# A decoder layer on one core: statistics of x moved, places of two groups joined, scatters spread, gated sum moved to TensorE

**Profiler page.** How to read it: one execution, slowest core, us unless ns; L and a number is a source line. 1 busy time by engine, 2 the same in 40 slices (tenths; PEclk the granted TensorE clock), 3 DMA queues, 4 the chain that set the end, 5 groups by cost and what they waited for, 6 DMA issues and landing times. The chain is left out here.

```text
span 495.3 us, 5891 instructions
## 1 busy us (share of the span) xinstructions
PE 337.0 (68%) x1697; PEld 225.6 (46%) x1697; DVE 305.9 (62%) x874; ACT 260.0 (52%) x458; POOL 239.5 (48%) x289
## 2 busy tenths in 40 slices
PE   1317557859897799969969779842447789999000
PEld 1103223336464465646546556640337756777000
DVE  1478999856999899999993544375136112212294
ACT  3645645558787797768517555621224354342150
POOL 4235756434654665354562230427725335546284
PEclk9999965759999899999889897985558899999655
DMA  4999200000000000000000000101110222110432
GB/s 93 313 241 344 78 1 1 0 0 1 0 2 0 2 1 2 0 2 0 1 22 4 0 0 1 64 1 37 49 43 31 71 64 78 48 52 18 121 85 64
DMA packets 29475, 23.97 MB, mean 48 GB/s; under 512 B 5448, under 2 KB 23943, under 8 KB 29440
## 3 DMA queue, kind: packets, MB, share of 16 engines
q1 hardware_dynamic: 27048, 19.50, 14.1%
q0 software_dynamic: 2304, 4.04, 2.5%
q10 hardware_dynamic: 88, 0.03, 0.0%
HBM read 13.73 MB, written 10.52 MB: 49 GB/s over the span
## 5 line engine op out<-in xcount | busy, mean ns | idle before, releaser
L1043 POOL TENSOR_TENSOR yD<-yD,hc 128x512 f32<-128x512 f32 x64 | 84.4, 1318 | 93.8 <-DVE hc L529 86.2
L1368 PE MATMUL bank<-yD,w 128*128 128x512 f32 x128 | 74.2, 664 | 15.9 <-ACT hid L1180 15.1
L494 DVE TENSOR_TENSOR_SCAN h<-a,bank 128x512 f32<-128x512 f32 x64 | 77.8, 1215 | 1.1 <-DVE bank L481 0.4
L1377 PE MATMUL bank<-w,hid 128*128 128x128 f32 x512 | 74.3, 292 | 0.5 <-DVE lg L610 0.5
L1377 PEld LDWEIGHTS bank<-w,hid 128*128 128x128 f32 x512 | 68.2, 204 | 10.1 <-issue 7.5
L1359 PE MATMUL bank<-rows,selid 99*128 99x512 bf16 x128 | 48.1, 463 | 32.9 <-DVE hc L529 30.9
L1104 POOL DMA_INDIRECT y_rows<-yslot,dest x40 | 38.9, 973 | 39.0 <-DVE yslot L852 22.5
L1180 ACT ACTIVATE hid<-bank,cols 128x512 f32<-128x512 f32 x64 | 43.4, 683 | 17.4 <-PE bank L1368 8.8
L481 DVE TENSOR_TENSOR bank<-bank,u 128x512 f32<-128x512 f32 x64 | 43.7, 683 | 13.1 <-PE bank L1359 12.9
L1031 POOL DMA_INDIRECT slots_in<-xrow,posu x32 | 32.4, 1012 | 33.1 <-DVE locs L674 16.3
L1359 PEld LDWEIGHTS bank<-rows,selid 99*128 99x128 bf16 x128 | 12.8, 107 | 77.8 <-DVE hc L529 57.7
(11 more groups left out here) (227 smaller groups left out, 606.4 us busy)
## 6 DMA issues: line engine op xcount, KB each, us to landing
slots_in<-yslot SPq DMA_DIRECT2D x10, 258.0 KB, 4.7
xe_tok<-slots_in SPq DMA_DIRECT2D x8, 258.0 KB
y_rows<-yslot SPq DMA_DIRECT2D x8, 256.0 KB, 4.5
x_tok<-in_x_dram SPq DMA_DIRECT2D x4, 256.0 KB, 4.7
w<-in_L_attn_up_w_dram SPq DMA_DIRECT2D x1, 1024.0 KB
yD<-y_rows SPq DMA_DIRECT2D x4, 256.0 KB, 4.7
xT<-y_rows SPq DMA_DIRECT2D x4, 256.0 KB, 5.3
out_dram<-acc SPq DMA_DIRECT2D x4, 256.0 KB, 2.3
```

Of the source, the lines that this page charges most:

```text
L494: ins = v.tensor_tensor_scan(state_of(k), decay_of(k).rearrange("p j n -> p (j n)"), drive_of(k), 0.0, ALU.mult, ALU.add)
L1043: pool.tensor_tensor(grp(yD, g), grp(yD, g), read_of(k), ALU.add).then_inc(summed, 1)
L1368: pe.matmul(bank[UP_BANKS[f % 2]][:, 0:width(g)], w1[:, e, f * P:(f + 1) * P], grp(yD, g), start=True, stop=True).then_inc(up_ps, 1)
L1377: ins = pe.matmul(bank[DOWN_BANK][:, j * P:(j + 1) * P], hid[:, m % 2, f, j * P:(j + 1) * P], w2[:, e, f, :], start=(f == 0), stop=(f == F ...
```

**Starting point.**

- median of three runs: 496.25 us (494.74 to 496.56)
- the profiled execution's own time: 497.08 us
- its span in the trace: 495.3 us
- mean granted clock of TensorE: 0.858 of full
- busy, share of the span: TensorE: 337.0 us, 68%
- VectorE: 305.9 us, 62%
- ScalarE: 260.0 us, 52%
- GpSimd: 239.5 us, 48%

**Modification.**

- **Statistics of x.** The loads of quads 1 to 3 of x move up in SP's queue, behind the six small weights and ahead of the `affine` rows. VectorE takes the statistics of quad 0 in slot -16 and of the other twelve tiles in slot -15, and GpSimd takes one root over twelve columns there. Before, each quad's statistics and root stood 16 slots ahead of its group's scan.
- **Bound.** The product and the maximum in `bound_drive` become one instruction, `tensor_tensor_reduce`.
- **Places.** Group 0 no longer does its own one-hots, counts, places and gates; group 1's steps 18 to 22 do them for tiles 0 to 7 at once. Eight first choices are then sent in the slots from 75 on, two in each.
- **Scatters.** Group 2's four firsts are sent two per slot (86, 87). The twelve seconds are sent in three parts: tiles 0 and 1 in slot 88, 2 to 9 in slot 90, 10 and 11 in slot 95.
- **Gated sum.** ScalarE writes, three in each expert's turn, 24 diagonal matrices with the gates of quads 1 to 3 (`spread_gates`, in the space of the decays). TensorE adds `acc` (by the identity) and the gated rows (by these diagonals) in three banks, `sum_rows`; VectorE takes the statistics of quads 1 to 3 from there and does quad 0 itself. ScalarE normalizes quads 0 to 2, VectorE multiplies and adds, and does quad 3 as before; GpSimd has only the roots.
- **Last experts.** The last expert's up and the one before's down are done in halves, alternating.

```diff
+def counted(g):
+
+    return range(0, START[2]) if g == 1 else tiles_of(g)
+
+
+def count_at(k, step):
+
+    g = att_at(k, step)
+    return None if g == 0 else g
...
+SECONDS_PARTS = {SECONDS_SLOT + 1: range(0, 2), SECONDS_SLOT + 3: range(2, 10), FIRSTS_SLOT + 9: range(10, 12)}
 
 
 def places_at(k):
 
     return G - 2 if k == FIRSTS_SLOT else next(
-        (g for g in range(G) if g != G - 2 and att_at(k, 21) == g), None)
+        (g for g in range(1, G) if g != G - 2 and att_at(k, 21) == g), None)
 
 
 def firsts_at(k):
 
 
     found = []
-    for g in range(G):
+    for g in range(1, G):
         first = next(s for s in range(NS * (G + 3)) if places_at(s) == g)
-        for n in range(SIZES[g]):
-            if k == first + (n // 2 if g < G - 2 else 0):
-                found.append((g, START[g] + n))
+        for n, i in enumerate(counted(g)):
+            if k == first + (n // 2 if g < G - 1 else 0):
+                found.append((g, i))
...
-                link(v.tensor_tensor(z2[:], quad(delta, g), bank[PRE_BANK][:], ALU.mult))
+                do(v.tensor_tensor_reduce(z2[:], quad(delta, g), bank[PRE_BANK][:], 1.0, 0.0, ALU.mult, ALU.max,
+                                          bound[:, g:g + 1]))
                 at["bmax", g] = n[0]
-                do(v.tensor_reduce(bound[:, g:g + 1], z2[:], AX.X, ALU.max))
...
-                if (g := pre_at(k, 0)) is not None:
-                    v.wait_ge(ld_x[g], 16)
-                    ln_stats(x_tok, quads(g), g, 0)
+                if k == PRE0:
+                    v.wait_ge(ld_x[0], 16)
+                    ln_stats(x_tok, quads(0), 0, 0)
                 if k == PRE0 + 1:
                     decays()
+                    for p in range(1, PG):
+                        v.wait_ge(ld_x[p], 16)
+                    ln_stats(x_tok, slice(GT, TILES), 1, 0)
...
-                if (g := att_at(k, 19)) is not None:
+                if (g := count_at(k, 19)) is not None:
                     choices(g)
...
-            for q in range(PG):
-                if q == 0:
-                    v.wait_ge(ld_y[0], 32)
-                    for i in range(GT):
-                        do(v.scalar_tensor_tensor(acc[:, i, :], first_y[:, i, :], g2[:, i, 0:1], acc[:, i, :],
-                                                  ALU.mult, ALU.add))
-                    v.wait_ge(dve_done, n[0])
-                for r, src in enumerate((first_y, second_y)):
-                    if q or r:
-                        v.wait_ge(weighted, GT * (2 * q + r))
-                        link(v.tensor_tensor(acc[:, quads(q), :], acc[:, quads(q), :], src[:, quads(q), :], ALU.add))
-                ln_stats(acc, quads(q), q, 4)
-                ln_center(quads(q), 2)
-                at["centered", q] = n[0]
-
+            def sum_stats(q):
+                v.wait_ge(sum_ps, q)
+                for j in range(GT):
+                    do(v.bn_stats(stats[:, q * GT + j, :], bank[q][:, j * P:(j + 1) * P]))
+                v.wait_ge(dve_done, n[0])
+                for j in range(GT):
+                    do(v.bn_aggr(mv[:, q * GT + j, :], stats[:, q * GT + j, :]))
+                v.wait_ge(dve_done, n[0])
+                at["stats", 4, q] = n[0]
+
+            def finish(q):
+                w = affine[:, 2, :].unsqueeze(1).to_broadcast([P, GT, P])
+                v.wait_ge(normed[4], q + 1)
+                link(v.tensor_tensor(acc[:, quads(q), :], acc[:, quads(q), :], w, ALU.mult))
+                link(v.tensor_tensor(acc[:, quads(q), :], acc[:, quads(q), :], x_tok[:, quads(q), :], ALU.add))
+                at["out", q] = n[0]
+
+            v.wait_ge(ld_y[0], 32)
+            for r, t in enumerate((first_y, second_y)):
+                for i in range(GT):
+                    do(v.scalar_tensor_tensor(acc[:, i, :], t[:, i, :], g2[:, i, r:r + 1], acc[:, i, :],
+                                              ALU.mult, ALU.add))
+                v.wait_ge(dve_done, n[0])
+            ln_stats(acc, quads(0), 0, 4)
+            sum_stats(1)
+            sum_stats(2)
+            finish(0)
+            sum_stats(3)
+            finish(1)
+            finish(2)
+            q = PG - 1
+            for j in range(GT):
+                i = q * GT + j
+                do(v.scalar_tensor_tensor(acc[:, i, :], bank[q][:, j * P:(j + 1) * P], mv[:, i, 0:1],
+                                          affine[:, 2, :], ALU.subtract, ALU.mult))
             v.wait_ge(rstd_done[4], PG)
-            ln_scale_add(acc, quads(PG - 1))
-            at["out"] = n[0]
+            ln_scale_add(acc, quads(q))
+            at["out", PG - 1] = n[0]
...
+            for p in range(1, PG):
+                load(x_tok[:, quads(p), :], x[quads(p)].rearrange("b t d -> t b d"), ld_x[p])
             for k, t in enumerate((ln_w, ln_b, ln_gamma, ln_beta, bv)):
                 load(affine[:, k, :], everywhere(t, P), ld_affine)
-            load(x_tok[:, quads(1), :], x[quads(1)].rearrange("b t d -> t b d"), ld_x[1])
...
-                if (g := pre_at(k, 0)) is not None:
-                    inverse_root(quads(g), g, 0)
+                if k == PRE0:
+                    inverse_root(quads(0), 0, 0)
+                if k == PRE0 + 1:
+                    inverse_root(slice(GT, TILES), 1, 0)
...
-                if k == SECONDS_SLOT + 1:
+                if k in SECONDS_PARTS:
                     pool.wait_ge(dve_done, at["seconds"])
-                    for i in range(START[G - 1]):
+                    for i in SECONDS_PARTS[k]:
                         dispatch(1, i)
...
-                sl = quads(q)
-                inverse_root(sl, q, 4)
-                if q < PG - 1:
-                    pool.wait_ge(dve_done, at["centered", q])
-                    pool.wait_ge(rstd_done[4], q + 1)
-                    pool.tensor_tensor(acc[:, sl, :], acc[:, sl, :],
-                                       rstd[:, sl].unsqueeze(2).to_broadcast([P, GT, P]), ALU.mult
-                                       ).then_inc(fin_done, 1)
-                    pool.wait_ge(fin_done, 2 * q + 1)
-                    pool.tensor_tensor(acc[:, sl, :], acc[:, sl, :], x_tok[:, sl, :], ALU.add
-                                       ).then_inc(fin_done, 1)
+                inverse_root(quads(q), q, 4)
...
+            def spread_gates(e):
+                if e == 0:
+                    act.wait_ge(dve_done, at["gates"])
+                for k in range(2 * GT + 3 * e, 2 * GT + 3 * (e + 1)):
+                    act.activation(by_gate[:, k, :], ident[:], ACT.Copy, scale=g2[:, k // 2, k % 2:k % 2 + 1]
+                                   ).then_inc(diag_done, 1)
...
-            act.wait_ge(dve_done, at["gates"])
-            for q in range(PG):
-                act.wait_ge(ld_y[q], 32)
-                for r, t in enumerate((first_y, second_y)):
-                    for i in range(q * GT, (q + 1) * GT) if q or r else ():
-                        act.activation(t[:, i, :], t[:, i, :], ACT.Copy, scale=g2[:, i, r:r + 1]
-                                       ).then_inc(weighted, 1)
+                spread_gates(e)
+
+            for q in range(PG - 1):
+                act.wait_ge(rstd_done[4], q + 1)
+                for j in range(GT):
+                    i = q * GT + j
+                    src = bank[q][:, j * P:(j + 1) * P] if q else acc[:, i, :]
+                    ins = act.activation(acc[:, i, :], src, ACT.Identity, bias=nmr[:, i:i + 1], scale=rstd[:, i:i + 1])
+                ins.then_inc(normed[4], 1)
...
             turn_expert(0)
-            for e in range(E2):
+            for e in range(E2 - 1):
                 expert_up(e)
-                if e + 1 < E2:
-                    turn_expert(e + 1)
+                turn_expert(e + 1)
                 if e:
                     expert_down(e - 1)
+            for part in (range(0, 2), range(2, FT)):
+                expert_up(E2 - 1, part)
+                expert_down(E2 - 2, part)
             expert_down(E2 - 1)
+
+            def sum_rows(q):
+
+                pe.wait_ge(ld_y[q], 32)
+                for j in range(GT):
+                    i = q * GT + j
+                    for r, t in enumerate((first_y, second_y)):
+                        ins = pe.matmul(bank[q][:, j * P:(j + 1) * P], by_gate[:, 2 * i + r, :], t[:, i, :],
+                                        start=False, stop=(r == 1 and j == GT - 1))
+                ins.then_inc(sum_ps, 1)
+
+            pe.wait_ge(acc_done, G)
+            for q in range(1, PG):
+                pe.matmul(bank[q][:], ident[:], acc[:, quads(q), :].rearrange("p j d -> p (j d)"),
+                          start=True, stop=False)
+            pe.wait_ge(diag_done, 2 * (TILES - GT))
+            for q in range(1, PG):
+                sum_rows(q)
```

83 lines of the change are left out of this document (39 added, 44 removed).

**Predicted.** Bounds by stage: VectorE or TensorE in the scan, TensorE's order, a dependent chain in the last attention, TensorE in the experts. Terms 4.1 + 4.4 - 2.5 + 2.6 + 0.8 + 2.5 = 11.9 gave 484.5 us, range 479.5 to 491.5.

**Outcome.** The kernel now needs 2.5% less time.

The changed kernel took 482.81 us in the median of nine runs (479.36 to 486.27), beside 495.29 for the kernel before in ten runs (494.01 to 496.56, and one of 562.08); the ratio is 0.975, 95% interval 0.9717 to 0.9782. The forecast was 484.5, and 12.5 us came of a sum of 11.9. The profiled execution, however, took 477.35 (span 475.5), less than any of the nine, and that of the kernel before 497.08, 1.8 above its median: two traces laid side by side show 19.8 us and not 12.5. Most of what follows is about that difference, and about which terms of the sum were their size.

What follows compares the result with a forecast made beforehand.

Steps and rivals of the forecast that it cites:

- The scatters' spreading: Last group's attention: second root 2.5 us earlier, `x_tok` gains 4.8, early load becomes the next wait; 2.6 remain (0 to 4.8).
- The experts: Last experts: interleaved halves move two down tiles about 1.7 us ahead; gain 0.8 us (0 to 2.5).
- The fused bound: Prologue and scan: product and maximum as one instruction, between 0.69 and about 1.4 us; gain taken as 0.5 in the prologue.
- the rival in which it wins nothing: Prologue and scan: the fused bound takes about 1.4 us, no gain; 1.7 us lost, total 486; no separate chance given.
- The end: Gated sums on TensorE and last normalization: gain 2.5 us (1.5 to 4.9), nearer TensorE's lower clock level.
- the forecast's two branches: Gated sums at the end: 1.5 us gained if TensorE's clock stays low, 4.9 at full speed or rising after quad 1.
- I take 0: Prologue: twelve more statistics and the longer GpSimd root hide in VectorE's idle time and before `delta` is needed; cost 0.
- Statistics and bounds in the scan: Scan and prologue: statistics moved out and fused bounds gain 4.1 us together (stated ends 0.9 and 6.7).
- The 4.4: Groups 0 and 1 placed together: TensorE's idle 3.64 us returns, plus up to 1.7 from its clock; 4.4 (3.6 to 5.3).
- The price of 2.5: Joint placing: group 1's longer places and eight scatters delay the GpSimd root behind them; 2.5 us lost (0 to 3.5).
- the rival "slower": TensorE at its lower clock from 251 to 331 us; decides from 26 us more such time, 35 gives 500; chance 0.05.
- nothing won on balance: GpSimd's longer scatter runs delay each root as much as they free, scan stage absorbed: 495 us; chance 0.05.

Runs made afterwards that it cites:

- `delta` behind the split: Kernel before plus one wait, GpSimd's first `delta` behind VectorE's row split: 493.09 us, 0.996; changed kernel with it and four first scatters behind the root: 474.81 us, 0.9612.
- places apart: Changed kernel with group 0's choices, counts, places, gates and scatters in their own slots again: 483.09 us, ratio 0.9772.

**Why the prediction was right, and where it was not.**

**The total.** 11.9 forecast, 12.5 measured. That they lie so close is partly luck: the prologue's stall was left out, the price at the root and the gain at the end were both taken too small, and which falls of TensorE's clock an execution meets moves the time by more than the difference. With `delta` behind the split in both kernels and four scatters out of the root's way, the change is worth 17.2 us by the ratios (0.996 less 0.9612), where the forecast's gains without the price add up to 14.4.

**Right.** The scatters' spreading: the second root 2.56 earlier than without it (forecast 2.5), `x_tok` 2.13 more (2.3), the early load then 2.1 late and ending last: 2.61 net, as in the sum, and 2.2 when undone. The experts: 0.6 and 0.66 for 0.8 in two pairs of traces, nothing in a third. The fused bound: 0.69 + 0.08, in the prologue a gain of 0.56 to 0.72 for 0.5, and not the rival in which it wins nothing. The Trainium skill's rule (VectorE: DVE Perf Modes, section "Two Vector instructions with no wait between them") has an operation with an accumulator output as two instructions; the trace agrees, with two rows, the second of 0.08 us.

**The end: the right mechanism, too small.** 2.5 was taken; it was 3.36 and 4.4 in two pairs of traces and about 5 timed. The first sum ran at the lower level and the others at the full one, which is the upper of the forecast's two branches (4.9).

**The prologue, taken at 0, is the step that failed.** "I take 0" asked only whether the long root ends before `delta` is needed on the path. It does. What counted was that `delta` itself had been holding up VectorE's split. The rows at 17.97 and 19.11 stood in the trace of before, 1.11 and 1.37, with 0.23 and 0.30 for the same kinds of instruction two rows on; I had not compared them. The Trainium skill states the mechanism (SBUF — State Buffer, section "Who interferes with whom"): a cast in a two-port mode, or an instruction with two SBUF inputs, is shut out while a GpSimd instruction holds the shared ports. The rows agree for GpSimd's instructions over 512 columns. They do not for the root, which has two SBUF inputs as well: VectorE's cast and subtraction ran at 0.23 and 0.30 inside the 2.30 that the profile gives it. The measurement decides.

**Statistics and bounds in the scan: not shown to be off.** 4.1 was forecast with the prologue. With the stall taken out of both kernels (`delta` behind the split in each), the mixture sum before group 0's choices comes at 222.00 before the change and at 215.98 to 218.98 after it, in six traces: 3.0 to 6.0 us, with the forecast inside. No run separates the statistics from the three later bounds there.

**Places: the gain not settled, the price mis-sized.** The 4.4 counted TensorE's idle 3.64 and its lower level behind the stall; both are gone in all eleven traces. 4.4 lies between the 3.3 and the 6.3 found against places apart, and below the 5.5 to 8.9 found against the two traces with the kernel before's placing (89.2 and 89.6 us for the stretch): it was not too large, and how much too small is open. The first pair of traces shows 8.94, the upper end, because the changed kernel's lacks the fall ahead of the stall, which most traces have. The price of 2.5 counted the root's delay, 1.8 measured, but not that TensorE's longer wait behind it would drop the level: 4.5 in all, 3.5 where undone. In the three traces with the eight scatters ahead of the root the stretch to the last mixture sum takes 19.9 us each time, in all others 15.4 to 16.6. That was the mechanism of the rival "slower", at the place where the prediction named it (a new wait at about 321, now 306); it came to 6.8 us at the lower level, far from the 26 that would have decided.

**Two side sums.** The low end of the 4.1 is 1.3 by its own terms and not 0.9, and "nothing won on balance" adds up to 496.6 and not 495. Neither enters the forecast.

**Why the trace shows 19.8 and the clock 12.5.** Shown: with the same instructions the first `hc` ends at 33.27, 34.39 or 35.37, by when x lands; the scan up to group 0's choices takes 182.7 to 185.7 us, the stage behind it 80.7 or 83.5 to 83.7, the early experts 22.6 to 25.1. The first trace of the changed kernel lies at the low end of the first three, so it is a favourable execution, and the trace of the kernel before was 1.8 us above its median. Not shown is which of these the longer timed runs hold, since one execution of each kernel's runs was traced. The stall is not the whole of it: with the wait pinned the ranges of the timed runs go from 1.2 us to 9.6.

**What to carry to other kernels.**

When an instruction's duration differs from its own kind's in the same trace, ask what ran beside it on the other engine before costing anything around it: 2 us lay open in two rows, and one wait was worth them. A stage's worth is its idle time plus what the lower clock behind it costs; a fall of the clock ahead of it can come and go with no edit at all, so look at the same place in several traces before a difference is laid to an edit. And a price on a feeding engine has to be taken with what the longer wait does to TensorE's level. Where an edit wins by the accident of a late transfer, pin the order that it stumbled on.

**What the runs showed of the hardware.**

- VectorE's casts and two-input instructions of 132 columns stretched from 0.23 to 0.30 us to 1.1 to 1.4, ending within 0.15 us of the end of a two-input GpSimd instruction over 512 columns beside them; GpSimd's took 1.27 in either case. A root over twelve columns did not stretch them.
- GpSimd's power, the main instruction of a root, takes 1.04 us for four columns and 2.30 for twelve: neither the same nor three times as much.
- TensorE at the lower level behind a wait of 3.74 us (24 matmuls 4.56), at the full one behind a wait of 2.02 at the same place (2.92). In all three traces with the longer wait the level fell there; of the eleven with the shorter one it fell in one, the kernel before with `delta` behind the split (eight matmuls 1.92, the 24 behind them 2.92 again).
- Stages of identical instructions took up to 3 us more or less by where the stretches at the lower level fell, even when the execution was within 0.1 us of another up to there (231.95: two matmuls of 512 columns in 1.91 us, in the other trace 1.02). That is as much as some edits are worth: a single pair of traces can't price a 2 us edit.
